# Expert tiles spread over steps 15 to 56, token weights behind the slots, scatters in halves

## The diff under test

The constants place the tiles: before, tile m ran in step 18 + m; now in the steps of TILE_STEPS, 15 to 56 without 21, 37 and 53. expert_out, save_y and sum_tile of a tile stay two steps behind. weigh() runs inside give_slots, right after the slots; the widening of hot_cols goes from before step 4 to after step 10. The first choice's and second choice's scatters are spread in new portions over steps 5 to 12, and the second choice's weight is copied and waited for by half of the tokens. The value bias of the second batch moves from step 15 to step 21. VectorE does save_y first and turn_tile after near(1). GpSimd multiplies gate by value before it waits for the tanh. w3's semaphores follow its own ring of 8.

```diff
-MOE_FIRST = 18
+DRAIN = 2
+TILE_STEPS = [s for s in range(15, 57) if s not in (21, 37, 53)]
-SCATTER = {(0, 5): (0, range(0, 6)), (0, 6): (0, range(6, 9)), (0, 7): (0, range(9, 12)), (1, 0): (0, range(12, 16)),
-           (1, 1): (1, range(0, 3)), (1, 2): (1, range(3, 6)), (1, 3): (1, range(6, 9)), (1, 4): (1, range(9, 12)),
-           (1, 5): (1, range(12, 16))}
+SCATTER = {5: [(0, 0, 8), (0, 8, 9)], 6: [(0, 9, 12)], 7: [(0, 12, 15)], 8: [(0, 15, 16), (1, 0, 3)], 9: [(1, 3, 5)],
+           10: [(1, 5, 8), (1, 8, 9)], 11: [(1, 9, 12)], 12: [(1, 12, 16)]}
...
-                if k == 1 and 0 in tiles:
+                if k == 1 and t0 % BLOCKS == 0:
 
-                    pool.wait_ge(scattered, 16 * TILES)
-                    pool.tensor_copy(xn_row[:, :, D + 1], wtop[:, :, 1]).then_inc(weights_ready, 1)
+                    cols = slice(t0, t0 + BLOCKS)
+                    pool.wait_ge(scattered[t0 // BLOCKS], 16 * BLOCKS)
+                    pool.tensor_copy(xn_row[:, cols, D + 1], wtop[:, cols, 1]).then_inc(weights_ready, 1)
...
+                pool.wait_ge(gv_saved, m + 1)
+                pool.tensor_tensor(gated[:, r, :], first, second, ALU.mult).then_inc(hid_chain, 1)
                 pool.wait_ge(tanh_ready, m + 1)
-                pool.tensor_tensor(gated[:, r, :], tanh_g[:, r, :], first, ALU.mult).then_inc(hid_chain, 1)
                 pool.wait_ge(hid_chain, 2 * m + 1)
-                pool.tensor_tensor(gated[:, r, :], gated[:, r, :], first, ALU.add).then_inc(hid_chain, 1)
+                pool.tensor_tensor(tanh_g[:, r, :], tanh_g[:, r, :], gated[:, r, :], ALU.mult).then_inc(hid_chain, 1)
...
-                pool.tensor_tensor(hid[:, r, :], gated[:, r, :], second, ALU.mult).then_inc(hid_ready, 1)
+                pool.tensor_tensor(hid[:, r, :], tanh_g[:, r, :], gated[:, r, :], ALU.add).then_inc(hid_ready, 1)
...
-                if (it, g) == (1, GROUPS - 1):
+                if (it, g) == (2, GROUPS - 3):
                     for n in range(HALVES, NCH):
                         add_value_bias(n)
...
                 dve.tensor_copy(slot[:], slot_f[:]).then_inc(slots_ready, 1)
 
+                weigh()
+
...
+            def widen_tiles():
+
+                dve.wait_ge(hot_ready, 1)
                 dve.tensor_scalar(hot_cols[:], tile_hot[:, 1, :].unsqueeze(2).broadcast_to([P, ETILES, 32]), 2.0, None, ALU.mult).then_inc(hot_ready, 1)
...
                 near(it, g, 0)
                 if 0 in between:
                     between[0]()
-                if going(m, 0):
-                    turn_tile(m, g)
-                if going(m, DRAIN):
-                    save_y(m, g)
+                if out_m is not None:
+                    save_y(out_m)
                 near(it, g, 1)
+                if m is not None:
+                    turn_tile(m)
```

More of the change, by code:

```diff
@@ L89 @@
 ADD = {(ITERS - 1, 5): 0, (ITERS - 1, 6): 1}
-SCATTER = {(0, 5): (0, range(0, 6)), (0, 6): (0, range(6, 9)), (0, 7): (0, range(9, 12)), (1, 0): (0, range(12, 16)),
-           (1, 1): (1, range(0, 3)), (1, 2): (1, range(3, 6)), (1, 3): (1, range(6, 9)), (1, 4): (1, range(9, 12)),
-           (1, 5): (1, range(12, 16))}
+SCATTER = {5: [(0, 0, 8), (0, 8, 9)], 6: [(0, 9, 12)], 7: [(0, 12, 15)], 8: [(0, 15, 16), (1, 0, 3)], 9: [(1, 3, 5)],
+           10: [(1, 5, 8), (1, 8, 9)], 11: [(1, 9, 12)], 12: [(1, 12, 16)]}
 V_GROUP = PAIRS
-DRAIN = 2
 RING = 4
@@ L102 @@
 assert GROUPS % RING == 0 and HALVES == 2
-assert MOE_FIRST + ETILES + DRAIN < ITERS * GROUPS - PAIRS
+assert len(TILE_STEPS) == ETILES and TILE_STEPS[-1] + DRAIN < ITERS * GROUPS - PAIRS - 1
 def far_is_delta(j, c):
@@ L134, with tile_of @@
 NEAR_GROUPS = [g for g in range(GROUPS) if near_parts(g // PAIRS, g % PAIRS)]
[L137 to L149, removed]
+def tile_of(it, g, lag=0):
+    s = it * GROUPS + g - lag
+    return TILE_STEPS.index(s) if s in TILE_STEPS else None
 def layer_kernel(nc, x, w_qkv, b_qk, b_v, w_out, b_out, consts, rel_t, wg_t, w12_t, w3_t, b123, out):
@@ L319, in layer_kernel @@
         hot_ready, b12_ready, b12_saved = sem("hot_ready"), sem("b12_ready"), sem("b12_saved")
-        zeros_ready, slots_clear, scattered = sem("zeros_ready"), sem("slots_clear"), sem("scattered")
+        zeros_ready, slots_clear = sem("zeros_ready"), sem("slots_clear")
+        scattered = [sem(f"scattered{i}") for i in range(3)]
         gen_toep_loaded, gen_reloaded = sem("gen_toep_loaded"), sem("gen_reloaded")
@@ L333, in layer_kernel @@
         tok_loaded = [sem(f"tok_loaded{i}") for i in range(2)]
-        w3_loaded = [sem(f"w3_loaded{i}") for i in range(RING)]
+        w3_loaded = [sem(f"w3_loaded{i}") for i in range(W3S)]
         w12_loaded = [sem(f"w12_loaded{i}") for i in range(RING)]
@@ L501, in load_tokens, with load_weights @@
                              rows[:, D:XCOLS].rearrange("(t p) c -> p t c", p=P)).then_inc(done, 16)
-            def load_weights(m, r):
+            def load_weights(m):
+                r = m % RING
                 e = sp.value_load(expert_i[0:1, ds(m, 1)], min_val=0, max_val=EXPERTS - 1)
                 sp.dma_start(w12_ring[:, r, :], w12_t[ds(e, 1), :, :].rearrange("e p f -> (e p) f")).then_inc(w12_loaded[r], 16)
-                if going(m, W3S):
+                if m >= W3S:
                     sp.wait_ge(y_done, m - W3S + 1)
-                sp.dma_start(w3_ring[:, m % W3S, :, :], w3_t[:, ds(e, 1), :, :].rearrange("p e f d -> p (e f) d")).then_inc(w3_loaded[r], 16)
+                sp.dma_start(w3_ring[:, m % W3S, :, :], w3_t[:, ds(e, 1), :, :].rearrange("p e f d -> p (e f) d")).then_inc(w3_loaded[m % W3S], 16)
             def step(it, g):
                 m = tile_of(it, g)
-                if isinstance(m, int) and m == -3:
+                if it * GROUPS + g == TILE_STEPS[0] - 3:
                     sp.wait_ge(experts_ready, 1)
                     for r in range(RING - 1):
-                        load_weights(r, r)
-                if isinstance(m, int) and m == -2:
-                    sp.wait_ge(scattered, 16 * TOPK * TILES)
+                        load_weights(r)
+                if it * GROUPS + g == TILE_STEPS[0] - 2:
+                    for done, n in zip(scattered, (BLOCKS, BLOCKS, TILES)):
+                        sp.wait_ge(done, 16 * n)
                     load_tokens(0)
-                if m >= 1 and m % GROUP == 1 and m // GROUP + 1 <= (ETILES - 1) // GROUP:
+                if m is not None and m % GROUP == 1 and m // GROUP + 1 <= (ETILES - 1) // GROUP:
                     load_tokens(m // GROUP + 1)
[L525 to L530, removed]
+                if m is not None and m + RING - 1 < ETILES:
+                    if m >= 1:
+                        sp.wait_ge(gv_ready, m)
+                    load_weights(m + RING - 1)
                 if it < ITERS - 1:
@@ L537, in _ @@
                 step(s // GROUPS, s % GROUPS)
-                if s == MOE_FIRST + ETILES + DRAIN:
+                if s == TILE_STEPS[-1] + DRAIN + 1:
                     sp.wait_ge(summed, 16 * ETILES)
@@ L641, in _, with scatter @@
             pool.wait_ge(ids_ready, 1)
-            def scatter(k, tiles):
-                if k == 1 and 0 in tiles:
-                    pool.wait_ge(scattered, 16 * TILES)
-                    pool.tensor_copy(xn_row[:, :, D + 1], wtop[:, :, 1]).then_inc(weights_ready, 1)
-                    pool.wait_ge(weights_ready, 2)
-                for t in tiles:
+            def scatter(k, t0, t1):
+                if k == 1 and t0 % BLOCKS == 0:
+                    cols = slice(t0, t0 + BLOCKS)
+                    pool.wait_ge(scattered[t0 // BLOCKS], 16 * BLOCKS)
+                    pool.tensor_copy(xn_row[:, cols, D + 1], wtop[:, cols, 1]).then_inc(weights_ready, 1)
+                    pool.wait_ge(weights_ready, 2 + t0 // BLOCKS)
+                for t in range(t0, t1):
                     pool.indirect_dma_start(out=xslot_dram, out_offset=bass.IndirectOffsetOnAxis(ap=slot[:, k, t:t + 1], axis=0),
-                                            in_=xn_row[:, t, :], in_offset=None).then_inc(scattered, 16)
+                                            in_=xn_row[:, t, :], in_offset=None).then_inc(scattered[2 if k else t // BLOCKS], 16)
             def sum_tile(m):
@@ L672, in normalise, with hidden @@
                                    ALU.mult).then_inc(o_normed, 1)
-            def hidden(m, g):
-                r = buffer_of(g, 0, 2)
+            def hidden(m):
+                r = m % 2
                 first, second = gv_sb[:, r, 0:DFF], gv_sb[:, r, DFF:GV]
+                pool.wait_ge(gv_saved, m + 1)
+                pool.tensor_tensor(gated[:, r, :], first, second, ALU.mult).then_inc(hid_chain, 1)
                 pool.wait_ge(tanh_ready, m + 1)
-                pool.tensor_tensor(gated[:, r, :], tanh_g[:, r, :], first, ALU.mult).then_inc(hid_chain, 1)
                 pool.wait_ge(hid_chain, 2 * m + 1)
```

(84 more changed lines are left out.)

## The program it belongs to

```
xn = layernorm(x)
scores = q @ k.T / sqrt(8) + rel_bias[clip(i - j + 128, 0, 256)]
attn = softmax(scores) @ v ; attn_out = attn @ W_out + b_out
gout = xn @ Wg.T ; topv, topi = top_k(gout, 2) ; w = softmax(topv)
h = silu(xn @ W1[e] + b1[e]) * (xn @ W2[e] + b2[e])
eo = h @ W3[e] + b3[e] ; moe = sum over the two experts of w * eo
out = x + attn_out + moe
```

## The kernel as it stood

| what | value |
|---|---|
| median of 3 runs | 351.78 us (350.24 to 351.96) |
| the profiled execution: time, span | 349.18 us, 347.4 us |
| PE busy | 328.3 us (95%) |
| ACT busy | 298.9 us (86%) |
| DVE busy | 236.7 us (68%) |
| POOL busy | 218.4 us (63%) |
| sum_tile on POOL waiting for its own earlier DMA | 26.8 us |
| first and last start of an expert_in weight load | 117.6 and 304.8 us |
| first and last scatter of rows on POOL, start | 60.88 and 102.66 us |

### Profiler output for the unedited kernel

The page is one execution under the profiler, slowest core; times in us unless marked ns, Lnnn a source line. Parts: engine busy times, 40 slices in busy tenths (PEclk is TensorE's granted clock), DMA queues, the critical chain, the costliest instruction groups (busy, mean ns, idle before and its releaser), DMA issues.

```text
span 347.4 us, 13369 instructions
## 1 busy us (share of the span) xinstructions
PE 328.3 (95%) x5363; PEld 171.8 (49%) x5363; DVE 236.7 (68%) x655; ACT 298.9 (86%) x530; POOL 218.4 (63%) x260
## 2 busy tenths in 40 slices
PE   5988999999999999999999999999998999999995
PEld 5567433322322355555665555555554656543333
DVE  7998769685088528983499538983598637990483
ACT  1867797899899999999999989999898989998980
POOL 8446900776773166977888787878776697972000
PEclk9999999999999999999999999999999999999999
DMA  7386899941356636766585946765676645232222
GB/s 172 75 269 142 278 182 268 278 135 54 90 152 162 114 88 168 145 172 109 137 155 104 220 100 157 144 168 105 143 153 148 128 97 136 54 52 61 74 62 60
DMA packets 75930, 47.86 MB, mean 138 GB/s; under 512 B 31206, under 2 KB 70310, under 8 KB 75851
## 3 DMA queue, kind: packets, MB, share of 16 engines
q1 hardware_dynamic: 68315, 41.65, 47.3%
q0 software_dynamic: 6640, 4.69, 10.1%
q10 hardware_dynamic: 912, 0.66, 1.0%
HBM read 34.15 MB, written 13.02 MB: 136 GB/s over the span
## 4 chain that ended last, share of the span: by engine, by line
PE 39%; DVE 16%; DMA 14%; ACT 13%; POOL 9%; issue 6%; SPq 1%; ACTq 0%; POOLq 0%; DVEq 0%
PE ps L1404 14%; PE ps L1326 14%; DMA sum_dram<-ytok,meta 13%; ACT probs L801 12%; PE ps L1350 5%; DVE ps L976 4%; POOL sum_dram L663 4%; PE ps L1364 2%; POOL gated L681 2%; POOL gated L679 2%; PE ps L1228 2%; DVE xn_row L864 2%; POOL hid L686 2%; DVE probs L921 1%; PE ps L1383 1%
## 5 line engine op out<-in xcount | busy, mean ns | idle before, releaser
L801 ACT ACTIVATE probs<-ps 128x512 f32<-128x512 f32 x384 | 201.9, 609 | 18.9 <-DVE ps L976 14.1
L1404 PE MATMUL ps<-q_aug,k_aug 128*32 128x512 bf16 x2048 | 160.9, 381 | 5.7 <-issue 0.9
L1326 PE MATMUL ps<-probs,v_aug 128*32 128x512 f32 x1024 | 132.8, 592 | 0.7 <-ACT probs L801 0.7
L1404 PEld LDWEIGHTS ps<-q_aug,k_aug 128*32 128x32 bf16 x2048 | 53.0, 95 | 117.3 <-ACT probs L801 75.7
L976 DVE SCALAR_TENSOR_TENSOR ps<-ps,ndelta,toep 128x256 f32<-128x256 f32 (+2 forms) x160 | 74.4, 513 | 38.8 <-PE ps L1404 37.7
L663 POOL DMA_INDIRECT sum_dram<-ytok,meta x39 | 61.9, 1587 | 34.5 <-DMA sum_dram<-ytok,meta 26.8
L976 DVE SCALAR_TENSOR_TENSOR ps<-ps,toep 128x384 f32<-128x384 f32 (+2 forms) x160 | 64.4, 449 | 20.8 <-PE ps L1404 20.3
L805 ACT ACTIVATE probs<-ps 128x1024 f32<-128x1024 f32 x64 | 63.5, 1029 | 8.4 <-PE ps L1404 8.4
L679 POOL TENSOR_TENSOR gated<-room,gv_sb 128x256 f32<-128x256 f32 x39 | 47.2, 1211 | 7.8 <-ACT room L809 7.8
L651 POOL DMA_INDIRECT xslot_dram<-xn_row,slot x32 | 31.1, 972 | 26.1 <-DVE wtop L963 16.9
L1326 PEld LDWEIGHTS ps<-probs,v_aug 128*32 128x32 f32 x1024 | 32.9, 110 | 20.4 <-ACT probs L801 1.6
(11 more groups left out here) (140 smaller groups left out, 216.4 us busy)
## 6 DMA issues: line engine op xcount, KB each, us to landing
w_ring<-in_w_t SPq DMA_DIRECT2D x39, 256.0 KB, 2.9
w_ring<-in_w_t SPq DMA_DIRECT2D x39, 128.0 KB, 3.0
q_aug<-parts_dram SPq DMA_DIRECT2D x144, 32.0 KB
k_aug<-parts_dram SPq DMA_DIRECT2D x48, 96.0 KB
toep<-ext_dram SPq DMA_DIRECT2D x4, 768.0 KB, 6.7
parts_dram<-room SPq DMA_DIRECT2D x8, 384.0 KB, 3.7
xslot_dram<-free_row SPq DMA_DIRECT2D x1, 2535.0 KB, 16.7
room<-xslot_dram SPq DMA_DIRECT2D x36, 64.0 KB
```

What stands on the lines that cost most here:

```text
L801: act.activation(p[:, j2 * CHUNK:(j2 + 1) * CHUNK], ps[:, 2 * (h % 2) + j2, :], ACT.Exp, scale=QSCALE).then_inc(probs_ready, 1)
L1326: last = mm(ps[32 * h:32 * h + VROW, PV_BANKS[c], :], v_aug[:, b * BLOCKS + j, at:at + VROW], probs[:, (g % 2) * HG + h, j2 * CHUNK:(j2 + ...
L1404: last = mm(ps[strip:strip + 32, 2 * (h % 2) + j2, :], k_aug[:, h, j * P + strip:j * P + strip + 32], q_aug[:, h, c * CHUNK:(c + 1) * CHUN ...
```

## Timing with the edit

Change in run time: +1.4%.

The kernel after takes 354.37 us (median of 6 runs, 353.7 to 357.84) against 351.01 us before (median of 6, 347.0 to 351.96). The ratio is 1.0137, with a 95% interval of 1.0089 to 1.0185: slower, by less than 2%. The profiled execution took 354.71 us with a span of 352.9 us; the one of before had 349.18 and 347.4 us.

The account below looks back on a forecast made before the run. TensorE was taken to set the pace in the tile stage. From 351.8 us, less 2.5 (GpSimd) and 0.5 (hot_cols), plus 5 (turn_tile loop), came 353.8, say 354 us; range 348.2 to 357.5 us.

Parts of the forecast that it names:

- TensorE sets the pace at 4.81 us a tile: Tile stage: without trouble one expert_in follows the other by 4.81 us on TensorE, 248.30 to 253.11.
- The heavy steps close a loop through turn_tile: Steps with heavy bias adds: expert_in waits for turn_tile behind near(1); 5.3 us against 4.92, 5 us lost in all.
- Start, end and three empty steps cancel: Tile stage: a tile costs about the same in step 15 as in 56, so its later end is step 56 in both.
- GpSimd catches up in the empty steps: Tile stage: three empty steps let GpSimd, late from scatter-add waits, catch up; 2.5 us won of 3.5 us excess.
- hot_cols leaves the stretch ahead of step 5: Ahead of step 5: hot_cols' 1.45 us leave, worth perhaps 0.5 us, as V's projection holds TensorE there too.

## Afterwards

### Why the prediction was right, and where its sum was not

The prediction said slower, 354 us, because turn_tile had moved behind the second head's bias adds and TensorE's expert_in would wait for VectorE. The kernel after takes 354.37 us, 1.37% more than before by the ratio on record (0.89 to 1.85%). With the turn alone put back before save_y the changed kernel took 350.56 us, a ratio of 0.9969 to the kernel before. So the moved turn is the main cause of the measured loss, in the sense that nothing of the loss is left without it. But it does most of its harm in company: with the moved turn kept and the tiles begun one step later (step 21 still empty, step 53 filled) the kernel took 351.01 us, a ratio of 1.0007. The loss needs both, the late turn and tokens that arrive late for tile 0.

Step by step:

- *TensorE sets the pace at 4.81 us a tile.* It held: undisturbed steps after are 4.81 us apart too.
- *The heavy steps close a loop through turn_tile, 0.3 to 0.5 us in each of some 20 steps, 5 us in all.* The mechanism was right and the size too large. (The pieces it listed for the loop add up to 5.48 us and not to the 5.3 us it went on with.) After the change expert_in stands 19 times for the turn, 0.3 to 0.6 us each but for one, and heavy steps are 5.07 to 5.28 us apart. But the step behind them takes 4.62 us and gives back 0.2, and part of the waits replaces stalls that were there before. The turn moved alone in the kernel before cost 0.74% (0.38 to 1.10%), 2.6 us; in its trace the stretch from step 18 to 56 grew by 2.40 us.
- *Start, end and three empty steps cancel.* This step failed. The tiles were begun at step 15 but their tokens were not there: the last row scatter started at 97.62 us and took 4.30 us to land, the token load's last part 3.81 us more from its issue at 103.97 us, and TensorE stood 3.77 us for the turn of tile 0. Behind that stall the granted clock fell, 0.66 in the mean from 108 to 112 us, and the next tile came 6.08 us later instead of 5.07. In all, steps 15 to 17 lost 6.7 us of span; about 1.5 of it is the work of three tiles (3 x 0.51: steps of 4.81 us instead of the 4.30 us from one step's exponentials to the next without a tile, 99.24 to 103.54 us before), which the empty steps were to give back. The prediction had priced the steps by their work and not followed the chain from the scatters to the first tile.
- *The same late tokens with the turn put back.* It was not harmless in the trace. The tokens are late there too; the stall was 2.03 us, the clock stayed at 1.00 and the next tile came in 4.90 us, and steps 15 to 17 still took 2.25 us more than their work, against 5.15 us in the change. The steps from 18 to 56 were 2.22 us shorter than before and made up for it. Whether the shorter stall follows from the order, or from the token load that happened to land in 2.26 us instead of 3.81, one trace of each can't tell. In both, TensorE's loads had run out near 104.4 us and the turn began the moment the last part landed, so the 1.7 us between the two stalls are not time that VectorE's list put in between. For the clock there is more: none of the six executions of the kernel after had a mean clock above 0.995, while four of the ten with the turn put back had 1.0 and seven of ten with the later start. A mean does not say where the clock was low: in one trace of a variant it was 0.61 from 24 to 28 us, at the start of the kernel.
- *GpSimd catches up in the empty steps, worth 2.5 us.* This was over-sized, and the runs don't show that it won anything. After, expert_out's loads stand 1.1 us for hidden's result, against 4.5 before; but with the turn moved alone in the kernel before, with no empty step, they stand 0.7 us, so the slower pace of the heavy steps is enough for that. With the old turn order and all three empty steps they stand 5.1 us, no less than before, and a single step of 5.77 us remains; GpSimd's own wait for its scatter-adds fell only from 26.8 to 24.1 us. In that trace the stretch from step 18 to 56 shrank by 2.22 us (186.31 to 184.09). The tiles missing from the three empty steps are worth 1.2 to 1.5 us of it (9.22 instead of 9.62 us for a pair, or 0.51 us each), and 1.2 us may be the waits of expert_out for its weights' DMA, which were there before and are not there after. No run isolates either.
- *hot_cols leaves the stretch ahead of step 5, 0.5 us.* Not shown. The exponentials of step 15 began at 103.16 instead of 103.54 us, 0.38 earlier, but in a trace of the kernel before with only the turn moved, which is the same up to there, they began at 105.13 us. The spread between executions is larger than the term.

The forecast came out near the time because two errors met: the heavy steps cost about half of the 5 us, GpSimd gave less than 2.5, and the late tokens, which it didn't have, filled the gap. That 354 and 354.37 us are so close is luck; that the kernel is slower through the moved turn is not.

Open: why the late tokens cost 2.9 us more in steps 15 to 17 with the new turn order than with the old one (5.15 against 2.25 us). The length of the stall (1.74 us) and the clock behind it (a next tile 1.2 us later) make up that difference in the two traces; whether the new order brings them about in every execution, and how, was not tried.

### What to carry to other kernels

When work is begun earlier, follow the chain of its first input to the new start, with landing times, before pricing the work itself: here the change brought the last row scatter forward by 5.04 us (102.66 to 97.62 us) and the first tile by three steps of 4.3 us, so the tile had its step but not its tokens. In an engine's in-order list, a short operation that another, saturated engine waits for belongs ahead of long ones that have slack; a 0.3 us transpose moved behind 0.9 us of adds cost 2.6 us in all, by 19 waits of at most 0.6 us each. An experiment that shifts a schedule also shifts what had been placed in its gaps, so check what else ran in the step that gets filled: with step 21, which had been kept empty for 3.75 us of other work on GpSimd, filled and step 53 empty instead, the ratio was 1.014 and not 1.0007.

### What the runs showed of the hardware

- The lower clock came back after one long stall in the midst of full work. A stall of 3.77 us was followed by a window at 0.66, one of 3.04 us by a window at 0.59; a stall of 2.03 us with the turn put back, one of 2.21 us with the later start as well (expert_out at 147 us) and one of 1.73 us in the kernel before (expert_out at 267 us) were followed by none. These are single cases, one trace each.
- Small DMAs in a chain take their time: a row scatter of GpSimd landed 4.30 us after its start and 4.09 us in the trace with the turn put back, and the 4 KB load of token numbers and weights 3.81 and 2.26 us after its issue. The Trainium skill, "DMA: Bandwidth & Descriptors", section "Anatomy of one DMA — SWDGE (gpsimd) path", gives about 2 us of fixed cost for a transfer by that path. These two last row scatters took about twice that, and the median of the 32 in the trace of after was 3.0 us.
